# Attention and ternary FFN on eight cores: the first part of tile 1's probabilities transposed on TensorE, and sixteen products of tile 0 placed earlier

### What is the reference?

```python
def ref(x, Q, K, VO, weight):                 # x (4, 4096, 1024) f32
    n = layernorm(x)
    xq, xk = n @ Q.T, n @ K.T                 # rank 64
    attn = softmax(xq @ xk.T / 32)            # 4096 x 4096 per batch
    x = x + attn @ (n @ VO)
    m = layernorm(x)
    w_scale = mean(abs(weight)) + 1e-8
    wq = clip(round(weight / w_scale), -1, 1)
    a_scale = max(abs(m), axis=-1) + 1e-8
    aq = round(clip(m / a_scale * 127, -128, 127))
    return x + (aq @ wq.T) * (w_scale * a_scale / 127)
```

### Which lines change?

The two DMA transposes `turn_p(1, 0)` and `turn_p(1, 1)` are gone. TensorE transposes these two blocks (`turn_probs`) into banks 4 and 5, at positions 5 and 7 of part A of tile 0, and VectorE copies them to `PTA[1]`. Four positions (sixteen products) of part A of tile 0 stand one after each of the last three token tiles and one behind the last projection; two stood behind the last projection before. `scores(1, 1)` moves with the last token tile, and the scores of tiles 4 and 5 stand one position later.

```diff
--- before.py
+++ after.py
@@ -27,16 +27,16 @@
 
 
 
-S_LOOP = {7: (0, 0), 11: (0, 1), 15: (0, 2), 19: (0, 3), 23: (0, 4), 28: (0, 5), 29: (1, 0)}
+S_LOOP = {7: (0, 0), 11: (0, 1), 15: (0, 2), 19: (0, 3), 23: (0, 4), 28: (0, 5), 29: (1, 0), 31: (1, 1)}
 S_KEPT = {12: (0, 0), 16: (0, 1), 20: (0, 2), 24: (0, 3), 30: (0, 4)}
-S_AFTER = [(1, 1), (1, 2), (1, 3), (0, 6), (0, 7)]
+S_AFTER = [(1, 2), (1, 3), (0, 6), (0, 7)]
 S_AT = {("A", 0, 6): [(1, 4)], ("A", 0, 7): [(1, 5)], ("A", 1, 0): [(1, 6)], ("A", 1, 1): [(1, 7)]}
 S_AT.update({("A", 1, 2 + p): [(2, p)] for p in range(4)})
 S_AT.update({("A", 1, 6): [(2, 4)], ("A", 1, 7): [(2, 5)], ("B", 0, 0): [(2, 6)], ("B", 0, 1): [(2, 7)]})
 S_AT.update({("B", 1, 1 + p): [(3, p)] for p in range(7)})
 S_AT.update({("", 2, 0): [(3, 7)]})
-S_AT.update({("", 2, 10 + p): [(4, 2 * p), (4, 2 * p + 1)] for p in range(4)})
-S_AT.update({("", 3, 5 + p): [(5, 2 * p), (5, 2 * p + 1)] for p in range(4)})
+S_AT.update({("", 2, 11 + p): [(4, 2 * p), (4, 2 * p + 1)] for p in range(4)})
+S_AT.update({("", 3, 6 + p): [(5, 2 * p), (5, 2 * p + 1)] for p in range(4)})
 S_AT.update({("", t, 1 + p): [(t + 2, p)] for t in range(4, NQ - 2) for p in range(8)})
 PHASES = [("A", 0), ("A", 1), ("B", 0), ("B", 1)] + [("", t) for t in range(2, NQ)]
 S_ORDER = [S_LOOP[i] for i in sorted(S_LOOP)] + S_AFTER
@@ -51,6 +51,8 @@
 V_AT.update({("", t, c): (t - 1, c) for t in range(4, NQ) for c in range(DC)})
 FF_LAST = NQ - 6
 F_AT = {("", t + 3, 8 + j): (t, j) for t in range(FF_LAST + 1) for j in range(DC)}
+
+P_TURN = {("A", 0, 5): (1, 0), ("A", 0, 7): (1, 1)}
 WTOT_AT = ("", 2, 2)
 
 
@@ -164,9 +166,10 @@
         EXP_POS = {u: n for n, u in enumerate(EXPS)}
 
         a_exp, a_o = sem("a_exp"), sem("a_o")
-        d_PA = [[sem(f"d_PA{t}{q}") for q in range(2)] for t in range(NE)]
-        v_xn, v_xT, v_nma, a_alpha, v_o, t_pva, a_oa = (sem("v_xn"), sem("v_xT"), sem("v_nma"), sem("a_alpha"),
-                                                         sem("v_o"), sem("t_pva"), sem("a_oa"))
+        d_PA = [[sem(f"d_PA{t}{q}") for q in range(2)] for t in range(1)]
+        v_xn, v_xT, v_nma, a_alpha, v_o, t_pva, a_oa, t_P, v_P = (sem("v_xn"), sem("v_xT"), sem("v_nma"), sem("a_alpha"),
+                                                         sem("v_o"), sem("t_pva"), sem("a_oa"),
+                                                                  sem("t_P"), sem("v_P"))
         v_wsum, t_wtot, v_ws, a_wq = sem("v_wsum"), sem("t_wtot"), sem("v_ws"), sem("a_wq")
         t_vo, v_hop, v_mv2, a_ln2, a_rstd2 = sem("t_vo"), sem("v_hop"), sem("v_mv2"), sem("a_ln2"), sem("a_rstd2")
         v_aq, a_hn, t_aT, a_aT, t_f, v_out = (sem("v_aq"), sem("a_hn"), sem("t_aT"), sem("a_aT"), sem("t_f"),
@@ -239,8 +242,6 @@
             turn_p(0, 1)
             for j in (2, 3, 4, 5):
                 weight(j)
-            turn_p(1, 0)
-            turn_p(1, 1)
             turn_p(0, 2)
             turn_p(0, 3)
             for j in (6, 7, 0, 1):
@@ -500,6 +501,9 @@
                                            in1=h[:, c], op0=OP.mult, op1=OP.add).then_inc(v_out, 1)
 
             weight_abs(2)
+            for q in range(2):
+                e.wait_ge(t_P, q + 1)
+                e.tensor_copy(out=PTA[1][:, 1024 * q:1024 * (q + 1)], in_=pbh[4 + q]).then_inc(v_P, 1)
             keep_scores(1, 4)
             keep_scores(1, 5)
             keep_scores(1, 6)
@@ -594,7 +598,7 @@
                 if t == 1 and q < 2:
                     e.wait_ge(d_PA[0][q], 16)
                 elif t == 2 and q < 2:
-                    e.wait_ge(d_PA[1][q], 16)
+                    e.wait_ge(v_P, q + 1)
                 elif t:
                     e.wait_ge(d_P[q], 16 * t if q >= 2 else 16 * (t - NE))
                 c = slice(1024 * q, 1024 * (q + 1))
@@ -752,8 +756,10 @@
                 for kb in range(first, first + 4):
                     if h == 0 and kb % 8 == 0:
                         q = kb // 8
-                        if kind == "A":
-                            e.wait_ge(d_PA[t][q], 16)
+                        if kind == "A" and t == 0:
+                            e.wait_ge(d_PA[0][q], 16)
+                        elif kind == "A":
+                            e.wait_ge(v_P, q + 1)
                         else:
                             e.wait_ge(d_P[q], 16 * (t + 1) if q >= 2 else 16 * (t + 1 - NE))
                     if kb == 0 and t > NE:
@@ -763,8 +769,7 @@
                     elif kb == 0 and t == 1:
                         e.wait_ge(a_kq, NG + 4)
                     elif kind == "B" and kb == 16 and t == 0:
-                        e.wait_ge(v_xT, 4)
-                        e.wait_ge(a_xT, NT - 4)
+                        e.wait_ge(v_P, 2)
                     elif kind == "B" and kb == 16:
                         e.wait_ge(a_oa, h + 1)
                     last = e.matmul(pb[o_bank(kind, t, h)][:], stationary[:, 128 * kb:128 * kb + 128],
@@ -775,6 +780,15 @@
                     last.then_inc(t_pv, 1)
                 elif kind == "A" and kb == 15:
                     last.then_inc(t_pva, 1)
+
+            def turn_probs(t, q):
+                e.wait_ge(a_exp, EXP_POS[t, q] + 1)
+                e.wait_ge(v_xT, 4)
+                e.wait_ge(a_xT, NT - 4)
+                for k in range(8):
+                    last = e.transpose(pbh[4 + q][:, 128 * k:128 * k + 128],
+                                       P[:, 1024 * q + 128 * k:1024 * q + 128 * k + 128], ident[:])
+                last.then_inc(t_P, 1)
 
             def pair_free(kind, t):
                 prev = pair_before(kind, t)
@@ -843,19 +857,21 @@
                     project(i // 4 - 1)
                 if i in S_LOOP:
                     scores(*S_LOOP[i])
-            scores(1, 1)
+                if i >= NT - 3:
+                    pv("A", 0, i - NT + 3)
+            scores(1, 2)
             project(NG - 1)
-            scores(1, 2)
-            pv("A", 0, 0)
+            pv("A", 0, 3)
             scores(1, 3)
             scores(0, 6)
-            pv("A", 0, 1)
             scores(0, 7)
             for kind, t in PHASES:
-                for pos in range(2 if (kind, t) == ("A", 0) else 0, 16 if kind == "" else 8):
+                for pos in range(4 if (kind, t) == ("A", 0) else 0, 16 if kind == "" else 8):
                     at = (kind, t, pos)
                     for u in S_AT.get(at, ()):
                         scores(*u)
+                    if at in P_TURN:
+                        turn_probs(*P_TURN[at])
                     if at in V_AT:
                         proj_out(*V_AT[at])
                     if at in F_AT:
```

### What did one profiled run look like?

How to read it: one execution, slowest core, us unless ns; L and a number is a source line. 1 busy time by engine, 2 the same in 40 slices (tenths; PEclk the granted TensorE clock), 3 DMA queues, 4 the chain that set the end, 5 groups by cost and what they waited for, 6 DMA issues and landing times.

```text
span 455.2 us, 7174 instructions; the slowest of 8 cores (449.2 to 455.2 us)
## 1 busy us (share of the span) xinstructions
PE 406.3 (89%) x1994; PEld 188.4 (41%) x1994; DVE 287.6 (63%) x665; ACT 151.7 (33%) x277; POOL 69.6 (15%) x90
## 2 busy tenths in 40 slices
PE   0267688599989899999999999999999999999995
PEld 0244344234434344444444444444444444444442
DVE  2678786457687584848474747474757575642665
ACT  0467882534357140504040404040414131300110
POOL 6677872000086000000000000000000000000000
PEclk9998889889999899999999999999999999999999
DMA  8999989994880918473849391919191919194124
GB/s 196 318 333 303 305 133 216 151 249 82 194 147 1 166 43 134 99 148 85 148 85 179 54 189 49 191 47 204 29 201 32 182 50 202 37 199 96 24 70 185
DMA packets 112566, 65.48 MB, mean 144 GB/s; under 512 B 102032, under 2 KB 102032, under 8 KB 112528
## 3 DMA queue, kind: packets, MB, share of 16 engines
q1 hardware_dynamic: 111344, 62.67, 61.7%
q0 software_dynamic: 1184, 2.36, 3.9%
HBM read 34.08 MB, written 8.39 MB: 93 GB/s over the span
## 4 chain that ended last, share of the span: by engine, by line
PE 77%; DMA 6%; issue 6%; DVE 5%; ACT 3%; SPq 1%; DVEq 0%; POOL 0%; ACTq 0%; POOLq 0%
PE pb L770 44%; PE pb L823 11%; PE pb L804 11%; PE pb L744 6%; DMA hx<-xb 4%; PE pb L734 3%; DMA wq<-P 2%; DVE S L347 1%; PE pb L718 1%; ACT PT L578 1%; SPq L182 1%; PE pb L833 1%; ACT xqT L585 1%; DVE hn L472 0%; DVE PT L370 0%
## 5 line engine op out<-in xcount | busy, mean ns | idle before, releaser
L770 PE MATMUL pb<-xn,PT 128*128 128x512 bf16 x960 | 242.5, 380 | 0.0
L347 DVE TENSOR_SCALAR_CACHE_REDUCE S<-pb 128x512 f32<-128x512 f32 x128 | 87.6, 691 | 95.6 <-PE pb L744 95.1
L770 PEld LDWEIGHTS pb<-xn,PT 128*128 128x128 bf16 x960 | 93.5, 98 | 114.2 <-issue 1.4
L626 ACT CAST O<-pb 128x512 bf16<-128x512 f32 x28 | 16.4, 585 | 195.0 <-PE pb L770 195.0
L601 ACT ACTIVATE P<-S,nm 128x1024 bf16<-128x1024 f32 x60 | 68.2, 1136 | 24.9 <-DVE nm L358 24.9
L804 PE MATMUL pb<-VOc,OT 128*128 128x512 bf16 x256 | 75.5, 380 | 0.0
L744 PE MATMUL pb<-xkT,xqT 66*128 66x512 bf16 x128 | 48.6, 387 | 6.1 <-DVE S L347 3.7
L718 PE MATMUL pb<-ident,xn 128*128 128x128 bf16 x256 | 22.5, 246 | 30.9 <-POOL xn L309 17.0
L334 DVE BATCH_NORM_STATS2 st<-W 128x6 f32<-128x512 f32 x52 | 33.4, 662 | 11.6 <-DMA W<-xb 11.5
L804 PEld LDWEIGHTS pb<-VOc,OT 128*128 128x128 bf16 x256 | 25.1, 98 | 30.6 <-issue 1.5
L823 PE MATMUL pb<-wq,aqT 128*128 128x512 bf16 x128 | 35.6, 379 | 0.0
(11 more groups left out here) (74 smaller groups left out, 272.5 us busy)
## 6 DMA issues: line engine op xcount, KB each, us to landing
W<-xb SPq DMA_DIRECT2D x36, 512.0 KB, 7.7
hx<-xb SPq DMA_DIRECT2D x12, 512.0 KB, 6.4
y<-W SPq DMA_DIRECT2D x9, 512.0 KB, 5.4
W<-wt SPq DMA_DIRECT2D x8, 512.0 KB, 9.0
y<-hx SPq DMA_DIRECT2D x6, 512.0 KB, 5.4
VOc<-vo POOLq DMA_DIRECT2D x1, 2048.0 KB, 20.8
PT<-P SPq DMA_TRANSPOSE x60, 3.3
OT<-O SPq DMA_TRANSPOSE x32, 2.5
```

What stands on the lines that cost most here:

```text
L347: e.tensor_scalar(out=S[:, 512 * j:512 * j + 512], in0=pb[s_bank(t, j)][:], scalar1=1.0, scalar2=None, op0=OP.mult, op1=OP.max, accum_out= ...
L770: last = e.matmul(pb[o_bank(kind, t, h)][:], stationary[:, 128 * kb:128 * kb + 128], xn[:, 1024 * kb + 512 * h:1024 * kb + 512 * h + 512], ...
```

### How fast was the old version?

| | before |
|---|---|
| time, median of 3 runs | 475.86 us (455.08 to 478.02) |
| the profiled execution, time | 456.91 us |
| the profiled execution, span of the slowest core (4) | 455.2 us |
| spans of the cores | 449.2 to 455.2 us |
| TensorE busy | 406.3 us, 89% |
| VectorE busy | 287.6 us, 63% |
| ScalarE busy | 151.7 us, 33% |
| share of the chain that ended last: TensorE, DMA, VectorE | 77%, 6%, 5% |

### Faster or slower?

Change in run time: -1.7%.

The changed kernel takes 447.63 us (447.34 to 447.83, four runs). The ratio to the kernel before is 0.9834, with a 95% interval of 0.981 to 0.9857: 7.6 us less (6.5 to 8.6) from about 455.2 us. Two of the first three times of the kernel before, 475.86 and 478.02 us, come from executions of a disturbed kind that every comparison and range here leaves out; so the new time is not to be set against the median of those three.

What follows compares the result with a forecast made beforehand. TensorE was taken to bound the kernel where the change acts; 5.0 us earlier plus 2.0 us of clock make 7.0 us, about half a microsecond given back, so from the profiled 456.9 us to 450.0 us, range 446.0 to 456.0.

Steps and rivals of the forecast that it cites:

- The wait for the DMA goes, tile 1 starts near 86.5 us: Tile 1's first product: at about 86.5 us instead of 91.48, after two transposes (1.2 us) and about 1 us behind the copies.
- 5.0 and 2.0 us, 7.0 together, for that stretch: Around tile 1's first product: 5.0 us from starting earlier, 2.0 us from TensorE's clock no longer slow behind the wait.
- The last projection comes 1 to 1.5 us later, and the moved products partly fill gaps: Around the last token tiles: sixteen moved products partly fill gaps of 0.46 and 1.05 us, delaying the last projection 1 to 1.5 us.
- Half a microsecond given back between 130 and 155 us: Between 130 and 155 us, with TensorE busy 21.62 and VectorE 19.66 of 25 us: about half a microsecond of gain lost.
- The other side, tile 0's third and fourth parts landing late: Tile 0's third and fourth parts: transposes meet crowded DMA queues, land late, the whole wait returns plus a few microseconds, 466 us.

### Why was the prediction right or wrong?

What made the kernel faster is, first, that TensorE transposes tile 1's first probabilities itself. With the two DMA transposes put back into the changed kernel it took 452.8 us instead of 447.6, so their removal is worth 5.2 us there. Part of that is the wait (3.49 to 5.99 us on the cores of the kernel before, none after), part is TensorE's clock, which fell behind the wait: with only a wait of 0.6 to 2.7 us put back at the same place, and tile 1's two blocks still transposed by TensorE, the kernel took 452.7 us, so fewer transposes in the DMA queues are not what gained the time. Second come the scores of tiles 4 and 5 one position later: alone, in the kernel before, they took it to 452.5 us, 2.9 us less. Together 8.1 us, for 7.6 us measured (6.5 to 8.6).

The two parts are not independent. With the scores of tiles 4 and 5 put back into the changed kernel it took 449.1 us, so there they are worth 1.5 us, and all the rest of the change 6.9 us against the 456.0 us of the kernel before beside it. The difference of about 1.5 us is what the fallen clock behind these scores' waits cost in the kernel before; with the transposes on TensorE it did not fall there in the execution that was traced. No run has the transposes as its only change.

- **The wait for the DMA goes, tile 1 starts near 86.5 us: right.** It starts at 83.3 to 85.9 us over the cores, and just ahead of it TensorE waits 0.69 us for VectorE, where 1 us was put behind the two copies (with the DMA transposes put back, and no copies, it waits 0.66 us at the same score, so how much of this the copies cost is not shown). From tile 1's first product to part B of tile 0 it is 8.67 us, against 10.59 us on core 4 before: 1.92 us of clock, put at 2.0.
- **5.0 and 2.0 us, 7.0 together, for that stretch: too large as a change of the kernel's time.** They were read from core 4, whose wait of 5.94 us was nearly the longest. Counted from the start of the last projection but one, tile 1's first product came 4.5 us earlier than on that core and the clock gave 1.9 us, 6.5 us together; on the other five cores that can be counted so it was 1.9 to 4.4 us and 1.5 to 3.1 us, 3.5 to 6.4 us together. The DMA's landing also differs from one execution to the next (2.88 to 4.66 us of waiting with the DMA transposes put back). As a change of the changed kernel's time the term measured 5.2 us.
- **The last projection comes 1 to 1.5 us later, and the moved products partly fill gaps: the delay right, the gain none.** It came 1.1 us later, and with the products put back the time was 447.6 us, the same. What was filled ahead of the projection was waited for behind it.
- **Half a microsecond given back between 130 and 155 us: this step failed.** It was argued from the load on both engines in that stretch, and the later place of the scores of tiles 4 and 5, which the diff shows, was given no term. Before, TensorE waited there for VectorE 1.35 us at tile 4's scores and, on seven of eight cores, 1.50 us at tile 5's. The clock fell behind the second wait on four cores and behind the first on a fifth (on core 4, four products in 1.91 us instead of 1.02). With the scores later these waits are gone and the clock stays at 1.00. A new wait of 1.3 us for a residual takes some back. From part B of tile 0 to the end it took 353.1 us before and 350.4 us after: 2.7 us won where 0.5 us was to be lost.
- **The other side, tile 0's third and fourth parts landing late: it did not come.** At most 0.7 us of waiting for such a block is seen, on two of the eight cores.

The terms of the sum, 7.0 us less 0.5 us, make 6.5 us and so 450.4 us; the forecast of 450.0 us is 0.4 us lower without a reason. That it lies near 447.63 us is luck in part, because the two errors work against each other: 7.0 us for 5.2 in the one stretch, 0.5 us lost for 2.7 us won in the other. As a change, 6.9 us from the profiled execution's 456.91 us was forecast. From that execution the median of the changed kernel is 9.3 us down, from the 455.2 us of the comparison 7.6 us.

### What carries over to other kernels?

A wait of TensorE is to be priced with the slow stretch behind it: here 2.6 us of waiting cost 5.3 us. So a wait for a DMA transpose is worth closing with a transpose on TensorE, even at 1.3 us of work for each block on two engines. Give each line of a diff a term of its own, shifts in a table of positions as well, and take a DMA's wait from all cores of the profile, not from one. Work moved ahead of a projection on which everything hangs delays it, and gained nothing here, where the engine then waited behind it.

### What did the runs show of the hardware?

- The clock can fall behind short waits, and not in step with their length. In the kernel with the wait put back, 1.45 us of waiting was followed by slow products (10.25 us for a stretch of 8.67 us) and 1.77 us on another core by none (8.67 us). Behind one and the same wait of 1.50 us for VectorE it fell on four of the seven cores that had it in the kernel before, and on none of eight with the scores put back into the changed kernel. One score took 0.38 us at the full level, 2.4 GHz, and 0.63 us at the half, 1.2 GHz. The Trainium skill, "TensorE: Matmul & The Clock Gate", section "What's actually happening", says that the clock gate's own events know these two states alone and that its timing is not tied to the kernel's start. The trace agrees with the first (0.38 and 0.63 us for a score). Equal waits with unequal outcomes fit the second, but no run here tests it. What decides between two equal waits stays open.
- In the kernel before, the two DMA transposes of 128x1024 bf16 issued from 80.91 us on (core 4) landed 9.4 and 10.3 us after their issue; the median of the sixty into `PT` is 3.3 us. The 2 MB load of `VOc`, which GpSimd issues at 69.56 us and which lands 20.8 us later, was in flight beside them. On every core of the three kernels that have this wait, TensorE's wait for these transposes ends 1.1 to 2.0 us after `VOc` has landed. That the load holds them up is not shown, as no run moved it, but its place is a rival remedy for the same wait.
